# Attention scores from float32 queries against four zero-padded key buffers, merged norms and new filler counts

### Which function is being tuned?

```
# f0: for each head n and each query set e
score = (q[n, e] @ k[n].T) * 4          # 16-dimensional rows, float32
prob  = softmax(causal(score)); out = prob @ v[n]
# f1: grouped heads, rotary embedding, one query set
score = (rope(q[n]) @ rope(k[n // 2]).T) * 0.25
prob  = softmax(causal(score)); out = prob @ v[n // 2]
# ahead of a1, f1, a3, f3, with two epsilons:
first = layernorm(h); second = layernorm(first) or rmsnorm(first)
```

### Which lines change?

Queries stay float32 and 128 rows high (QF, a head in rows 32n to 32n+15). Keys go into four float32 buffers KM, one for each head, that are zero outside the head's rows. Row 32n+16 of the keys holds 1, and after the first pass the negated maxima are added to that row of the queries, through a float32 product with the identity and one addition on VectorE for each query set. Splitting, stacking and the DMA of the maxima are gone. `dve_norm_twice` computes both norms from one set of statistics. Counts of fillers are new in most stages.

```diff
-        Q6 = FB[0:99, 3 * W:11 * W].bitcast(BF16).rearrange("p (h n) -> p h n", n=LB)
-        K6 = FB[0:99, 11 * W:13 * W].bitcast(BF16).rearrange("p (h n) -> p h n", n=LB)
...
+        QF = [F[3 + e] for e in range(E0)]
+        KF = F[7]
+        KM = sb("keys_by_head", [128, NH, LB])
...
+        def dve_norm_twice(dve, src, first, second, n, eps1, eps2, tag):
+            for t in range(n):
+                dve.bn_stats(bn6[:, t, :], src[:, t, :])
...
+            dve.tensor_scalar(st_var[:, 0:n], bn2[:, :, 1], eps1, None, ALU.add)
+            dve.tensor_scalar(st_var[:, n:2 * n], bn2[:, :, 1], 1.0 + eps2, eps1 * eps2, ALU.mult, ALU.add)
+            dve.drain().then_inc(S(tag + "_var"), 1)
+            dve.tensor_tensor(first, src, bc(bn2[:, :, 0], D), ALU.subtract)
+            dve.wait_ge(S(tag + "_std"), 1)
+            dve.reciprocal(st_rstd[:, 0:2 * n], st_std[:, 0:2 * n])
+            dve.drain()
+            ins = dve.tensor_tensor(second, first, bc(st_rstd[:, n:2 * n], D), ALU.mult)
+            dve.tensor_tensor(first, first, bc(st_rstd[:, 0:n], D), ALU.mult)
...
-        def pe_stack(pe, tag, nt, project):
...
-        def act_stack(act, tag, nt, fill):
...
-        def dve_stack(dve, tag, nt):
...
         def attend_pe(pe, tag, ne):
-            SA = chan(f"{tag}_score", pairs(0, 8))
+            SA = chan(f"{tag}_score", pairs(0, 6))
+            M = chan(f"{tag}_mrows", pairs(6, 8))
+            def minus_maxima(e):
...
+                pe.wait_ge(S(f"{tag}_maxima"), e + 1)
+                for i in range(TB):
+                    ins = pe.matmul(ps[:, i // CT, (i % CT) * P0:(i % CT + 1) * P0], Mp[:, i, e, :],
+                                    P("ident")[0:P0, 0:P0], start=True, stop=True)
+                ins.then_inc(M.full, 1)
...
-                                ins = pe.matmul(ps[0:P0, m, 0:wd], Q6[0:96, e * NH + n, tcols(i)],
-                                                K6[0:96, n, kc * CH:kc * CH + wd], start=True, stop=True)
+                                ins = pe.matmul(ps[0:P0, m, 0:wd], QF[e][:, tcols(i)],
+                                                KM[:, 2 * p + m, kc * CH:kc * CH + wd], start=True, stop=True)
...
-            pe_fill(pe, 2.8, (SA.n_put - 2) % 4 * 2)
-            pe.wait_ge(S(f"{tag}_maxima"), 1)
...
-            pe_fill(pe, 4.0)
-            pe.wait_ge(S(f"{tag}_mplaced"), 48)
+            pe_fill(pe, 1.0, (SA.n_put - 2) % 3 * 2)
+            minus_maxima(ne - 1)
+            pe.wait_ge(SA.free, SA.n_put)
+            pe_fill(pe, 1.2, 0)
...
-                            ins = pe.matmul(ps[0:P0, m, 0:wd], K6[0:99, n, tcols(j)],
-                                            Q6[0:99, e * NH + n, c * CH + off:(c + 1) * CH], start=True, stop=True)
+                            ins = pe.matmul(ps[0:P0, m, 0:wd], KM[:, 2 * p + m, tcols(j)],
+                                            QF[e][:, c * CH + off:(c + 1) * CH], start=True, stop=True)
...
-        def attend_sp(sp, tag, ne):
...
         def attend_dve(dve, tag, oT, ne):
+            def minus_maxima(e):
+                ps, w = M.get()
+                dve.wait_ge(M.full, w)
+                q = QF[e].rearrange("p (c n) -> p c n", c=2)
+                dve.tensor_tensor(q, q, ps[:, :, 0:CH], ALU.add).then_inc(M.free, 1)
...
-            pe_fill(pe, 8.7)
+            pe_fill(pe, 6.0)
...
-            dve_norm(dve, h[:, :, :], Xs, T, D, 1e-5, "a1_x")
-            dve.drain()
-            dve_norm(dve, Xs, xn[:, :, :], T, D, 1e-5, "a1_n").then_inc(S("a1_normed"), 1)
+            dve_norm_twice(dve, h[:, :, :], Xs, xn[:, :, :], T, 1e-5, 1e-5, "a1_n").then_inc(S("a1_normed"), 1)
...
+                pool.memset(Mp, 0.0).then_inc(S("f0_cleared"), 1)
```

More of the change, by code:

```diff
@@ L209, in audio_tower @@
         vtok = sb("vtok", [P0, T, 128])
-        Q6 = FB[0:99, 3 * W:11 * W].bitcast(BF16).rearrange("p (h n) -> p h n", n=LB)
-        K6 = FB[0:99, 11 * W:13 * W].bitcast(BF16).rearrange("p (h n) -> p h n", n=LB)
[L214 to L218, removed]
-        ones3 = sb("ones3", [3, P0], BF16)
[L221 to L227, removed]
+        QF = [F[3 + e] for e in range(E0)]
+        KF = F[7]
+        KM = sb("keys_by_head", [128, NH, LB])
+        Mp = FB[0:P0, 8 * W:8 * W + TB * E0 * 128].rearrange("p (i e c) -> p i e c", i=TB, c=128)
+        mp = FB[0:P0, 8 * W:8 * W + TB * E0 * 128].rearrange("p (i e n d) -> p i e n d", i=TB, n=NH, d=32)
+        M3 = sb("M3", [P0, TB, 3], BF16)
+        MR = sb("MR", [3, LB], BF16)
+        ones3 = sb("ones3", [3, P0], BF16)
         mx = sb("mx", [P0, E0, NH, 2, TB])
@@ L250, in audio_tower @@
         Mh, kxm = F[12][0:32, 128:192], F[12][0:32, 192:448]
-        wrq, wrk = F[11][0:64, 0:128], F[11][0:64, 128:256]
+        wrq, wrk = F[12][0:64, 256:384], F[12][0:64, 384:512]
         prod = [FB[0:P0, 3 * W:3 * W + 4096], SCB[0:P0, 0:4096]]
@@ L315, in dve_norm @@
             return dve.tensor_tensor(dst, src_c, bc(r, f), ALU.mult)
+        def dve_norm_twice(dve, src, first, second, n, eps1, eps2, tag):
+            for t in range(n):
+                dve.bn_stats(bn6[:, t, :], src[:, t, :])
+            dve.drain()
+            for t in range(n):
+                dve.bn_aggr(bn2[:, t, :], bn6[:, t, :])
+            dve.drain()
+            dve.tensor_scalar(st_var[:, 0:n], bn2[:, :, 1], eps1, None, ALU.add)
[4 more added lines that the diff above has]
+            dve.reciprocal(st_rstd[:, 0:2 * n], st_std[:, 0:2 * n])
+            dve.drain()
+            ins = dve.tensor_tensor(second, first, bc(st_rstd[:, n:2 * n], D), ALU.mult)
+            dve.tensor_tensor(first, first, bc(st_rstd[:, 0:n], D), ALU.mult)
+            return ins
         def act_table(act, func):
@@ L444, in conv_pe @@
             pe.transpose(ps[:, 0:TAIL], xtail[:, :], P("ident")[0:TAIL, 0:TAIL]).then_inc(A.full, 1)
-            pe_fill(pe, 3.5)
+            pe_fill(pe, 2.7)
             pe.wait_ge(S("conv_pairs"), 2)
@@ L648, in sx_dve @@
             dve.drain()
-        STACK_OF = [(0, 2, 3), (1,)]
-        def pe_stack(pe, tag, nt, project):
[L659 to L684, removed]
-        def act_stack(act, tag, nt, fill):
[L688 to L699, removed]
@@ L725, in attend_pe @@
-        def attend_pe(pe, tag, ne):
[L727 to L730, removed]
-            SA = chan(f"{tag}_score", pairs(0, 8))
+        def attend_pe(pe, tag, ne):
+            SA = chan(f"{tag}_score", pairs(0, 6))
+            M = chan(f"{tag}_mrows", pairs(6, 8))
+            def minus_maxima(e):
+                ps, w = M.put()
+                if w > 0:
+                    pe.wait_ge(M.free, w)
+                pe.wait_ge(S(f"{tag}_maxima"), e + 1)
[3 more added lines that the diff above has]
+                ins.then_inc(M.full, 1)
@@ L732, in attend_pe @@
             for e in range(ne):
+                if e == 0:
+                    pe.wait_ge(S(f"{tag}_keys"), 2)
+                pe.wait_ge(S(f"{tag}_qk"), e + 1)
                 for i in range(TB):
@@ L736, in attend_pe @@
                         diag = i // CT == kc
+                        both = []
                         for p in range(2):
                             ps, w = SA.put()
+                            both.append(ps)
                             if w > 0:
@@ L741, in attend_pe @@
                             for m in range(2):
-                                n = 2 * p + m
-                                ins = pe.matmul(ps[0:P0, m, 0:wd], Q6[0:96, e * NH + n, tcols(i)],
-                                                K6[0:96, n, kc * CH:kc * CH + wd], start=True, stop=True)
-                                if diag:
+                                ins = pe.matmul(ps[0:P0, m, 0:wd], QF[e][:, tcols(i)],
+                                                KM[:, 2 * p + m, kc * CH:kc * CH + wd], start=True, stop=True)
+                            if not diag:
+                                ins.then_inc(SA.full, 1)
+                        if diag:
+                            for ps in both:
+                                for m in range(2):
                                     ins = pe.matmul(ps[0:P0, m, wd - P0:wd], identb[0:P0, 0:P0], maskqk[:, :],
                                                     start=False, stop=True, skip_group_check=True)
-                            ins.then_inc(SA.full, 1)
-            M = chan(f"{tag}_mrows", pairs(0, 2))
-            ps, w = M.put()
+                                ins.then_inc(SA.full, 1)
+                if e >= 1:
+                    minus_maxima(e - 1)
             pe.wait_ge(SA.free, SA.n_put - 1)
-            pe_fill(pe, 2.8, (SA.n_put - 2) % 4 * 2)
-            pe.wait_ge(S(f"{tag}_maxima"), 1)
[L755 to L758, removed]
+            pe_fill(pe, 1.0, (SA.n_put - 2) % 3 * 2)
+            minus_maxima(ne - 1)
+            pe.wait_ge(SA.free, SA.n_put)
+            pe_fill(pe, 1.2, 0)
             SB = chan(f"{tag}_scoreT", pairs(0, 6))
             OC = chan(f"{tag}_o", singles(6, 8))
```

(168 more changed lines are left out.)

21 lines of the change are left out of this document (5 added, 16 removed).

### What does the profiler show before the change?

The page is one execution under the profiler, slowest core; times in us unless marked ns, Lnnn a source line. Parts: engine busy times, 40 slices in busy tenths (PEclk is TensorE's granted clock), DMA queues, the critical chain, the costliest instruction groups (busy, mean ns, idle before and its releaser), DMA issues.

```text
span 3567.2 us, 61287 instructions
## 1 busy us (share of the span) xinstructions
PE 3047.1 (85%) x25520; PEld 2100.8 (59%) x25520; DVE 2000.7 (56%) x3604; ACT 1167.6 (33%) x1864; POOL 591.3 (17%) x327
## 2 busy tenths in 40 slices
PE   7888589889789788759989998998999888888878
PEld 4555256557557556646468557646755475654746
DVE  5666873463464554534356355445535857767586
ACT  3333124324324333222022103302212635445353
POOL 3222700000000000000500230050023413324041
PEclk9999679779789788879989999998999999999999
DMA  3000000000000000100000000000000000000000
GB/s 127 4 4 0 0 2 1 2 2 2 1 2 1 2 2 1 39 10 1 1 2 1 1 1 1 1 1 2 2 1 1 1 4 1 1 4 1 4 1 3
DMA packets 11114, 21.20 MB, mean 6 GB/s; under 512 B 9449, under 2 KB 9689, under 8 KB 9945
## 3 DMA queue, kind: packets, MB, share of 16 engines
q1 hardware_dynamic: 10840, 17.29, 1.3%
HBM read 16.17 MB, written 0.76 MB: 5 GB/s over the span
## 4 chain that ended last, share of the span: by engine, by line
PE 33%; DVE 28%; issue 10%; DVEq 9%; PEld 8%; ACT 6%; PEldq 2%; DMA 2%; ACTq 1%; POOL 1%; SPq 0%; POOLq 0%
PE psum L334 9%; DVE mx L834 6%; PE psum L354 4%; DVEq L1938 4%; DVE SCB L1939 4%; PE psum L776 3%; PE psum L791 3%; DVEq L591 2%; PEld psum L1705 2%; PEld psum L1704 2%; DVE SCB L592 2%; PE psum L373 2%; PEld psum L334 2%; ACT FB L361 2%; DMA FB<-MR 1%
## 5 line engine op out<-in xcount | busy, mean ns | idle before, releaser
L334 PE MATMUL psum<-identb 128*128 128x128 bf16 x13780 | 900.8, 233 | 56.5 <-issue 26.0
L334 PEld LDWEIGHTS psum<-identb 128*128 128x128 bf16 x13780 | 876.4, 106 | 97.9 <-issue 64.8
L1768 POOL TENSOR_TENSOR FB<-FB 124x2048 f32<-124x2048 f32 (+4 forms) x60 | 111.6, 1860 | 2037.5 <-DVEq L1754 2030.7
L1896 POOL TENSOR_TENSOR SCB<-SCB,FB 128x744 f32<-128x744 f32 x128 | 225.8, 1764 | 570.3 <-DVE SCB L1939 546.5
L320 ACT ACT_TABLE_LOAD x120 | 154.0, 1283 | 431.1 <-SPq L2182 426.3
L834 DVE TENSOR_REDUCE mx<-psum 124x2 f32<-124x248 f32 (+2 forms) x360 | 242.7, 749 | 13.4 <-PE psum L746 13.4
L821 ACT ACTIVATE SCB<-psum 124x744 f32<-124x744 f32 x360 | 212.4, 653 | 113.1 <-PE psum L779 99.7
L743 PE MATMUL psum<-FB 96*124 96x124 bf16 (+2 forms) x720 | 194.8, 376 | 40.7 <-DVE mx L834 30.9
L1939 DVE TENSOR_TENSOR_SCAN SCB<-SCB,psum 128x743 f32<-128x743 f32 x128 | 217.7, 1701 | 11.4 <-issue 1.8
L354 PE MATMUL psum<-FB,weights 64*128 64x372 f32 (+5 forms) x432 | 176.7, 553 | 47.6 <-ACTq L363 19.9
L855 DVE COPY SCB<-psum 128x372 f32<-128x372 f32 x40 | 21.8, 545 | 336.3 <-PEq L796 336.3
(11 more groups left out here) (369 smaller groups left out, 4797.2 us busy)
## 6 DMA issues: line engine op xcount, KB each, us to landing
weights<-pack_dram SPq DMA_DIRECT2D x3, 1497.0 KB, 17.9
tree_w<-selectors_dram SPq DMA_DIRECT2D x1, 2048.0 KB, 10.7
tree_w<-w2s_dram SPq DMA_DIRECT2D x1, 2048.0 KB
tree_w<-w2s_dram SPq DMA_DIRECT2D x1, 2032.0 KB
tree_w<-ups_dram SPq DMA_DIRECT2D x1, 1920.0 KB, 10.9
vtok<-x_dram SPq DMA_DIRECT2D x8, 186.0 KB
tree_w<-selectors_dram SPq DMA_DIRECT2D x1, 960.0 KB, 6.2
weights<-pack_dram SPq DMA_DIRECT2D x1, 790.0 KB, 4.3
```

The lines of the kernel that those rows point to most:

```text
L334: pe.matmul(PS[:, bank, 384:512], identb[:, :], identb[:, :], start=True, stop=True)
L1896: pool.tensor_tensor(RC[k % 2], RS[k % 2], CS[k % 2], ALU.mult).then_inc(S(f"a3{dn}_read"), 1)
```

### What were the times without the change?

| what | value |
|---|---|
| time, median of 3 (lowest, highest) | 3602.82 us (3582.73, 3620.62) |
| profiled execution: time, span | 3569.44 us, 3567.2 us |
| mean granted TensorE clock | 0.902 |
| TensorE busy (weight loads) | 3047.1 us, 85% (2100.8 us, 59%) |
| VectorE, ScalarE, GpSimd busy | 2000.7, 1167.6, 591.3 us |
| fillers, L334 | 900.8 us, 13780 products |
| chain that ended last | PE 33%, DVE 28%, issue 10%, DVEq 9%, PEld 8%, ACT 6% |

### What happened to the run time?

The kernel now needs 6.5% more time.

The changed kernel takes 3820.74 us (median of four, 3817.81 to 3839.22) where the kernel before took 3592.78 us in the same series (3565.21 to 3620.62): a ratio of 1.0654, interval 1.0617 to 1.069. It is 6.5% slower. The profiled execution took 3822.53 us.

The account below looks back on a forecast made before the run. VectorE's reductions bound the first score pass, mostly TensorE the second; float32 makes TensorE bind both. 4 x (72 - 24 + 4 - 5) - 37 - 15 = +136 us on 3603 gives 3740 us, range 3630 to 3850.

Parts of the forecast that it names:

- The main cause: Both score passes of the attention: float32 products add 72 us per batch element in the first loop, 16 in the second.
- the placing of the maxima: Between the score passes, first-loop attention: its 11.7 us and the first pass's 48 give way to 84, +24 us.
- First pass: Scores for the maxima: TensorE overtakes VectorE, about 21 us a set where 12 stood, 84 us for four sets.
- Second pass: Second score pass, first-loop attention: nothing hides the float32 products, 13 + 12 = 25 us a set, +48 for four.
- 28 full widths: Products of a set in each pass: 36 products, 10,400 columns, priced at about 17.5 us in float32 against 5.4.
- Splitting and stacking: Stage ahead of the first-loop passes: about 34 us removed, near 10 remain for projections and copies, -24 us an element.
- The first element: First batch element of the first-loop attention: it also loses a slowed copy of the splitting stage, 15 us once.
- Merged norms: Norms on VectorE: a second set of statistics and what follows saved, some 2.3 us sixteen times, -37 us.
- Fitted fillers: New filler counts: perhaps -5 us an element.
- The way to "not slower": First loop: denser TensorE work lifts the clock, fillers end with what they cover; 35 us less an element, about 3600.

### Why the prediction had the direction and missed the size

The measured loss is 228 us by the medians; 136 us were predicted, and 3820.74 us lie inside the range of 3630 to 3850, near its upper end. Most of the gap is savings that did not come (some 66 us), less of it float32 products that cost more than forecast (some 21 us).

**The main cause was named rightly.** The time rose because the score products became float32 and both passes became TensorE's work at full clock. With both passes reading the bf16 halves of the same buffers, and nothing else changed, the kernel takes 3400.1 us instead of 3820.7: the float32 operands cost 421 us, and all the rest of the change gives back 198 us (ratio 0.9452 to the kernel before). In the two traces 9 of these 421 us stand in loop 0, which doesn't use the operands. The prediction's own split was 400 us for the products (336 in the first loop's attention, 64 in the second's) and 264 us saved, the placing of the maxima among them.

**First pass: right.** A set (one query set of one batch element, 36 products a pass, 20 sets in all) was to go from 12 us, paced by VectorE, to 21 us, paced by TensorE. Measured: 21.1 us with float32 products and 14.15 us with this pass alone reading bf16 halves, which made the kernel 160 us faster. In the second element of the first loop the pass and the placing of the maxima grew by 29.4 us where 24 were forecast.

**Second pass: the mechanism was right, the term too small.** 13 us a set were to become 25; they became 26.7. With this pass alone reading bf16 halves a set took 13.6 us, and the kernel 287 us less, against the 240 us forecast. The step that failed is scaling a float32 product's 0.62 us by its columns, "28 full widths" for 36 products, 17.5 us a set. In the trace one product takes 2.69 / 4 = 0.67 us at 372 columns, 1.87 / 4 = 0.47 at 248 and 1.06 / 4 = 0.265 at 124, where a third of 0.62 would be 0.21: with 20, 8 and 8 of them 19.3 us a set. The bf16 products came to 5.9 us (0.80, 0.58 and 0.38 us for four) where 5.4 stood. The difference is 13.4 us a set instead of 12.1, 26 us of the 47 missing in 20 sets; 12 more stand in loop 0 of the traces, and the rest is open. In the first pass eight products of 372 columns took 5.05 us, 0.63 each, so the surplus is not a fixed price of a float32 product; what makes it in the second pass was not settled. The Trainium skill, FP8 and Floating Point Precision, section TensorE Precision Notes, says that true float32 takes four passes through the array. The trace agrees roughly: 2.69 us against 0.80 us for four products of 372 columns, 3.4 times.

**Splitting and stacking: right in kind, 3 us an element too much.** 24 us were to go; 20.9 went. About 10 us were allowed for what stays, but the ten projections ran at a granted clock of 0.50 (1.2 GHz) and alone took 12.76 us.

**The first element won more than thought.** Before, its splitting stage was slowed while GpSimd worked on other weights: a cast on VectorE took 8.45 us there and 0.55 in the next element. 15 us were given for that. From its start to the first reduction the element took 78.4 us before and 32.4 after, 46.0 less where the second one had 20.9 less; as a whole it lost 39.3 us where the second one lost 64.0, so 24.7 were won.

**Merged norms: this step failed.** 37 us were to come from 16 norms of 2.3 us each. Alone, in the kernel before, the merged norms changed nothing that could be measured (0.9985, interval 0.9961 to 1.0008). In the first a1 the transposes behind the norm waited for 147 fillers that ended 1.7 us after it, and at none of the 16 places did TensorE wait for a merged norm; before, its waits there that the norms ended came to about 8.5 us, so not much more could be won. The prediction took time off VectorE without asking which engine ended last there. Shorter fillers let some of it through: the last loop was 845.4 us before, 842.1 with the norms alone and 835.8 with the whole change but the old counts (the same instructions there, so 6 us come and go), and 823.9 to 826.3 us in four traces with the new counts.

**Fitted fillers: failed as a saving of 5 us an element.** With the old counts put back the changed kernel took 3820.2 us, the same. Beside the shorter fillers there are longer ones, such as that at the end of a1 (2.4 to 5.5): VectorE's wait for the next element grew from 5.5 to 9.4 us at the second element's end. What the last loop won by the new counts, 9.9 us in the traces, the loops of the two attentions lost (8.7 and 4.7 us).

**Loop 0 was not foreseen.** It holds no attention, and its trace is 18.6 us longer. In two stretches of 16 us the granted clock was 0.59 and 0.63 instead of 1.00. The same instructions took 392.8, 393.6 and 396.8 us in the traces of the three variants that read bf16 halves in the first pass, the second or both, so 9 to 13 us of the 18.6 come and go with the same code; what lowers the clock there was not settled.

**The way to "not slower"** was a higher granted clock from denser TensorE work. The clock did rise, 0.902 to 0.925, and was 1.00 through the second pass. But that pass had a clock of 1.00 before as well, and the first pass, at 0.71 before, was VectorE's, busy for 48.5 of its 49.0 us, so nothing was won there.

### What carries over to other kernels?

Splitting float32 operands into bf16 parts that one bf16 product takes together pays for its preparation when the operands are used in many products: here some 34 us of preparation an element served 288 products, and float32 operands cost 421 us in all where the rest of the change, preparation included, saved 198. Before time is taken off an engine, look at what ends last at that place, fillers included: time saved beside a fixed count of fillers that ends later is worth nothing until the count is cut too. Price narrow products from rows of their own width and not by their columns: one of 124 columns took 0.265 us in the second pass, where a third of the 0.62 us of 372 columns is 0.21.

### What did the runs show of the hardware that was not expected?

The granted clock can be low in a stretch in which TensorE's records show it busy throughout. Two stretches of loop 0 in the changed kernel, and the stretches of the same work in the variant with bf16 halves in the first pass, whose instructions there are the same (columns: us, busy time of PE, PEld, DVE, ACT, POOL, then granted clock, DMA share, GB/s):

```profile
62.00:78.00 16.00, 16.00 (x42) 4.54 (x41) 12.09 (x11) 4.58 (x5) 7.16 (x5) 0.59 0.00 0
258.00:274.00 16.00, 16.00 (x43) 4.64 (x44) 12.13 (x10) 4.01 (x5) 7.41 (x5) 0.63 0.00 0
```

```profile
62.00:78.00 16.00, 15.24 (x62) 5.03 (x60) 15.56 (x13) 5.83 (x7) 10.91 (x7) 1.00 0.00 0
253.00:269.00 16.00, 16.00 (x68) 5.56 (x67) 15.56 (x13) 5.49 (x6) 10.91 (x7) 1.00 0.00 0
```

At the lower clock 42 or 43 records of products fill the 16 us that 62 or 68 fill at 1.00, and VectorE, busy for 15.56 us otherwise, is busy for 12.1. A bf16 operand that is read with a step of two elements out of a float32 buffer cost next to nothing: four products of 372 columns took 0.80 us this way, and 0.77 us packed in the kernel before.
